# Causal attention with an FP4 feed-forward: pairs of heads in two row tiles of TensorE instead of one

### What is the reference?

```python
# x: (1, 2048, 128); 16 heads of 8; weights scaled by 5.2 to 8
q, k, v = split_heads(ln(x) @ Wq.T, ln(x) @ Wkv.T)      # fp32
sim = einsum('bhid,bhjd->bhij', q * 8 ** -0.5, k)
sim = where(causal_mask, -max, sim)
e = exp(sim - max(sim, -1))
x = x + (einsum('bhij,bhjd->bhid', e, v) / (sum(e, -1) + 1e-8)) @ Wo.T
g, y = fp4_linear(ln(x), w_gate), fp4_linear(ln(x), w_up)   # inner size 352
x = x + fp4_linear(silu(g) * y, w_down)                     # fp4: blocks of 16, inputs and weights
```

### Which lines change?

A head gets 64 partitions of its own: rows step 8 apart, with places 0 to 5 for the products of parts, and 6, 7 and (in the lower or upper 32) 14 for the maxima. The two heads of a pair stand in partitions 0 to 63 and 64 to 127, and their products go to two PSUM banks in turn. A unit is a segment and eight heads (4 units for 8); a score or a probability step fills two banks with 32-row groups of both heads. QP is half as large. The mask on probabilities becomes a zeroing of their exponentials by GpSimd, the maxima are put into QP by a product of the whole unit's QP that is copied back, the ones of KP fill all partitions before the keys are spread, and the scheduler's estimates, ranks and patience are other numbers.

```diff
-UNITS = [(s, g) for s in range(SEGS) for g in range(QUADS)]
+UNITS = [(s, g) for s in range(SEGS) for g in range(OCTS)]      # OCTS = 2
+PARS = (0, 1)
-BANK_SHARE = {"score": 2, "prob": 5}
+BANK_SHARE = {"score": 4, "prob": 4}
-PATIENCE = {"pe": 0.13, "act": 0.58, "vec": 0.03, "pool": 0.19, "sp": 0.07, "dma": 0.0}
-RANK = {"score": -5.81, "max": -20.66, "ffn": 6.82, "weights": 41.99, "setup": (-15.0, -14.0, -13.0, -12.0, -11.0), "proj_v": 5.9,
-        "pv_lag": -0.43}
+PATIENCE = {"pe": 0.12, "act": 0.32, "vec": 0.09, "pool": 0.07, "sp": 1.08, "dma": 0.0}
+RANK = {"score": -1.98, "max": -17.17, "ffn": 22.64, "weights": 116.36, "setup": (-13.96, -14.74, -13.80, -4.60, -1.88),
+        "proj_v": -33.37, "pv_lag": -0.52}
 # DMA: products of parts to their rows
-                    sp.dma_start(dst[r:MAX_ROW:PRODUCTS], parts[:, block_no(b), which[r]]).then_inc(qk_spread[b], 16)
+                    sp.dma_start(dst[r:P:ROW_STEP], parts[:, block_no(b), which[r], 0:block_tiles(b) * P]).then_inc(qk_spread[b], 16)
 # GpSimd
+                elif kind == "zero":
+                    pool.wait_ge(prob_done, exp_no["exp", *a] + 1)
+                    nc.gpsimd.affine_select(out=block, in_=block, compare_op=ALU.is_ge, fill=0.0, base=CORES - 1,
+                                            pattern=[[0, QUAD], [CORES, SUB]], channel_multiplier=-1).then_inc(prob_zeroed, 1)
 # TensorE, scores
                         for h in range(QUAD):
-                            k, head = divmod(h, 2)
-                            mm = pe.matmul(ps[GROUP * h:GROUP * (h + 1), slot, col:col + w], QP[:, 2 * g + k, head, sub * SUB:(sub + 2) * SUB],
-                                           KP[:, 2 * g + k, k0:k0 + w], start=(col == 0), stop=True, skip_group_check=True)
+                            for par in PARS:
+                                rows = slice(HALF_ROWS * par, HALF_ROWS * (par + 1))
+                                mm = pe.matmul(ps[GROUP * h:GROUP * (h + 1), slots[par], col:col + w],
+                                               QP[rows, QUAD * g + h, sub * SUB:(sub + 2) * SUB],
+                                               KP[rows, QUAD * g + h, k0:k0 + w], start=(col == 0), stop=True, skip_group_check=True)
 # TensorE, probabilities (w is n = 16 to 128 columns now, was 2 * n)
-                    for k in range(2):
+                    for h in range(QUAD):
                         for c in range(0, P, GROUP):
-                            mm = pe.matmul(tile[c:c + GROUP, k * w:(k + 1) * w], KP[:, 2 * g + k, kt * P + c:kt * P + c + GROUP],
-                                           QP[:, 2 * g + k, :, subs.start * SUB:subs.stop * SUB],
-                                           start=(k == 0), stop=True, skip_group_check=True)
-                    if on_diagonal(s, kt):
-                        for c in range(0, P, GROUP):
-                            mm = pe.matmul(tile[c:c + GROUP].rearrange("p (h i) -> p h i", h=QUAD)[:, :, 0:SUB],
-                                           ident_b[:, c:c + GROUP], prob_mask[:].rearrange("p (h i) -> p h i", h=QUAD),
-                                           start=False, stop=True, skip_group_check=True)
+                            for par in PARS:
+                                rows = slice(HALF_ROWS * par, HALF_ROWS * (par + 1))
+                                mm = pe.matmul(ps[c:c + GROUP, slots[par], h * w:(h + 1) * w],
+                                               KP[rows, QUAD * g + h, kt * P + c:kt * P + c + GROUP],
+                                               QP[rows, QUAD * g + h, subs.start * SUB:subs.stop * SUB],
+                                               start=(h == 0), stop=True, skip_group_check=True)
 # TensorE, value products: still 128 rows, one step for each of the two heads
                     for h in range(QUAD):
-                        mm = pe.matmul(ps[GROUP * h:GROUP * h + DH + 1, ACC_BANK, P - n:P], V1[:, kt, g * QUAD + h, :],
-                                       probs[:, i % P_RING, h * n:(h + 1) * n], start=(kt == 0),
+                        mm = pe.matmul(ps[GROUP * h:GROUP * h + DH + 1, ACC_BANK, (par + 1) * P - n:(par + 1) * P],
+                                       V1[:, kt, 2 * (QUAD * g + h) + par, :],
+                                       probs[:, i % P_RING, h * n:(h + 1) * n], start=(kt == 0 and par == 0),
                                        stop=(kt == key_tiles(s) - 1), skip_group_check=True)
 # TensorE, maxima
-                        for r in range(GROUPS):
-                            mm = pe.matmul(ps[MAX_ROW:MAX_ROW + 3, b, r * P:(r + 1) * P], neg_parts[:, a[0], :, r],
-                                           ident_b[:], start=True, stop=True, skip_group_check=True)
+                        mm = pe.matmul(bank, ident_b[:], QP[:, QUAD * g:QUAD * (g + 1), s * P:(s + 1) * P],
+                                       start=True, stop=True, skip_group_check=True)
+                        for par in PARS:
+                            rows = HALF_ROWS * par + GROUP
+                            heads = ps[rows:rows + GROUP, b].rearrange("p (h i) -> p h i", i=P)
+                            for r in range(GROUPS):
+                                mm = pe.matmul(heads[:, :, r * GROUP:(r + 1) * GROUP], neg_parts[:, u, GROUPS * par + r],
+                                               ident_b[:].rearrange("p (h i) -> p h i", i=GROUP),
+                                               start=False, stop=True, skip_group_check=True)
```

More of the change, by code:

```diff
@@ L48 @@
 QUAD = 4
-QUADS = HEADS // QUAD
+OCTS = PAIRS // QUAD
+HALF_ROWS = P // 2
 PARTS_MAX = 4
@@ L55 @@
 PRODUCTS = len(Q_PARTS)
-MAX_ROW = 2 * DH * PRODUCTS
+ROW_STEP = 8
+MAX_COLS = (6, 7, 14)
 ONES_BY_VEC = 3
@@ L187, in whole_in_bank, with users @@
     return b in SPLIT_ON_VEC[1:]
+def users(step):
+    if step[0] == "score":
+        return [("red", *step[1:], par) for par in PARS]
+    if step[0] == "prob":
+        return [("exp", *step[1:], par) for par in PARS]
+    return [("down", step[1])] if step[0] == "down_0" else [step]
 def stages(step):
@@ L195, in stages @@
         bank = score_banks(UNITS[u][0])[j]
[L196 to L202, removed]
+        return ("pe", 0.215 + 0.11 * sum(diag for *_, diag, _ in bank)),
+    if kind == "red":
+        return ("vec", 0.6),
+    if kind == "prob":
+        return ("pe", max(0.03 + prob_width(UNITS[a[0]][0], a[1]) / 600, 0.3)),
+    if kind == "exp":
+        return ("act", 0.06 + 4 * prob_width(UNITS[a[0]][0], a[1]) / 1180),
+    if kind == "zero":
+        return ("pool", 0.24),
+    if kind == "pv":
+        return ("pe", 0.16 + prob_width(UNITS[a[0]][0], a[1]) / 1200),
     if kind == "quant":
@@ L263, in needs @@
         return part_there + (after("qp_zero") if b == "q" else [])
-    if kind == "score" and eng == "pe":
+    if kind == "score":
         blocks = ["q", bank_chunk(score_banks(UNITS[a[0]][0])[a[1]])]
         return after("ones") + [need for b in blocks for r, _ in spreads(b) for need in after("spread", b, r, extra=DMA_LATENCY)]
+    if kind == "red":
+        return after("score", *a[:2])
     if kind == "max" and eng == "vec":
-        return [need for j in range(len(score_banks(UNITS[a[0]][0]))) for need in after("score", a[0], j)]
+        return [need for j in range(len(score_banks(UNITS[a[0]][0]))) for par in PARS for need in after("red", a[0], j, par)]
+    if kind == "max" and a[0] == 0:
+        return after("neg_zero")
     if kind == "prob":
[L270 to L274, removed]
+        return after("max_T", a[0])
+    if kind == "exp":
+        i = EXPS.index(tuple(a))
+        return after("prob", *a[:2]) + (after("pv", *EXPS[i - P_RING]) if i >= P_RING else [])
+    if kind == "zero":
+        return after("exp", *a)
     if kind == "pv":
-        u, kt = a
+        u, kt, _ = a
         c = kt // TILES
-        return (after("prob", u, kt) + after("proj_v", c) + after("counts", c) +
+        return (after("zero" if on_diagonal(UNITS[u][0], kt) else "exp", *a) + after("proj_v", c) + after("counts", c) +
                 (after("acc", u - 1) if kt == 0 and u > 0 else []))
     if kind == "acc":
-        return after("pv", a[0], key_tiles(UNITS[a[0]][0]) - 1) + ([(("out_T", a[0] - 1), "pe", 0.0)] if a[0] > 0 else [])
+        u = a[0]
+        last = key_tiles(UNITS[u][0]) - 1
+        return after("pv", u, last, PARS[-1]) + ([(("out_T", u - 1, par), "pe", 0.0) for par in PARS] if u > 0 else [])
+    if kind == "out_T" and eng == "pe":
+        return after("acc", a[0])
     if kind == "attn_T" and eng == "pe":
-        return [need for g in range(QUADS) for need in after("out_T", UNITS.index((a[0], g)))]
+        return [need for g in range(OCTS) for par in PARS for need in after("out_T", UNITS.index((a[0], g)), par)]
     if kind == "quant":
@@ L315 @@
 PROBS = [(u, kt) for u, (s, _) in enumerate(UNITS) for kt in range(key_tiles(s))]
+EXPS = [(u, kt, par) for u, kt in PROBS for par in PARS]
```

(92 more changed lines are left out.)

185 lines of the change are left out of this document (97 added, 88 removed).

### What did one profiled run look like?

One profiled execution on the slowest core, in us unless ns is written; L12 is line 12 of the kernel. 1 busy time (PEld: TensorE's weight loads), 2 busy tenths in 40 slices (PEclk: granted clock), 3 DMA queues, 4 the chain that ended last, 5 costly groups with the idle time before them and its releaser, 6 DMA issues.

```text
span 122.9 us, 6332 instructions; the slowest of 8 cores (118.8 to 122.9 us)
## 1 busy us (share of the span) xinstructions
PE 107.1 (87%) x2770; PEld 88.8 (72%) x2770; DVE 90.6 (74%) x287; ACT 69.1 (56%) x151; POOL 42.7 (35%) x104
## 2 busy tenths in 40 slices
PE   3999999699999958888997998988797589999952
PEld 3999698455798736745796786877577479999841
DVE  4789999389898967787998899779474036949600
ACT  4953584553386865555995886779689232120220
POOL 7568192775675200100020020022485805000440
PEclk9999999999999999999999999999999955899995
DMA  2993858767200000000000000000000000000000
GB/s 55 234 287 82 234 157 253 178 198 209 59 5 5 5 3 5 5 5 0 5 5 5 5 0 8 5 8 0 5 5 5 5 0 0 5 0 0 5 21 21
DMA packets 5166, 6.45 MB, mean 52 GB/s; under 512 B 635, under 2 KB 4219, under 8 KB 5139
## 3 DMA queue, kind: packets, MB, share of 16 engines
q1 hardware_dynamic: 4563, 4.74, 13.9%
q0 software_dynamic: 288, 0.79, 2.3%
q10 hardware_dynamic: 288, 0.52, 1.8%
HBM read 1.98 MB, written 0.13 MB: 17 GB/s over the span
## 4 chain that ended last, share of the span: by engine, by line
PE 73%; issue 8%; DVE 5%; DMA 3%; POOL 3%; ACT 2%; SPq 2%; POOLq 0%; ACTq 0%
PE ps L1121 14%; PE ps L1048 14%; PE ps L1079 13%; PE ps L1098 13%; DMA KP<-parts 3%; PE ps L1174 3%; PE ps L1141 3%; PE ps L1084 3%; SPq L742 2%; PE ps L1103 2%; PE ps L1154 2%; PE ps L1189 1%; ACT probs L854 1%; PE ps L1150 1%; PE ps L1135 1%
## 5 line engine op out<-in xcount | busy, mean ns | idle before, releaser
L854 ACT ACTIVATE probs<-ps 128x512 f32<-128x512 f32 (+3 forms) x96 | 40.7, 483 | 13.9 <-PE ps L1103 8.8
L944 DVE TENSOR_REDUCE part_max<-ps 128x1 f32<-128x512 f32 x64 | 40.7, 684 | 8.1 <-PE ps L1084 5.4
L1098 PE MATMUL ps<-QP,KP 128*32 128x256 bf16 (+7 forms) x768 | 33.5, 242 | 1.5 <-issue 0.9
L1079 PE MATMUL ps<-KP,QP 128*32 128x512 bf16 (+1 forms) x320 | 31.9, 360 | 2.8 <-issue 1.7
L1121 PE MATMUL ps<-probs,V 128*9 128x128 f32 (+7 forms) x768 | 32.2, 242 | 2.1 <-ACT probs L854 1.6
L1048 PE MATMUL ps<-ident_b 128*128 128x128 bf16 x370 | 27.0, 236 | 2.0 <-POOL ident_b L767 2.0
L1048 PEld LDWEIGHTS ps<-ident_b 128*128 128x128 bf16 x370 | 25.2, 108 | 3.9 <-POOL ident_b L767 2.0
L1098 PEld LDWEIGHTS ps<-QP,KP 128*32 128x32 bf16 x768 | 21.5, 96 | 4.9 <-ACT probs L854 1.9
L1121 PEld LDWEIGHTS ps<-probs,V 128*9 128x9 f32 x768 | 19.2, 90 | 5.7 <-ACT probs L854 1.8
L1103 PE MATMUL ps<-prob_mask,ident_b 128*32 128x64 bf16 x256 | 16.3, 192 | 1.3 <-issue 1.3
L817 POOL CAST neg_parts<-neg_max 128x4 bf16<-128x4 f32 x8 | 1.5, 187 | 42.2 <-DVE neg_max L952 42.2
(11 more groups left out here) (109 smaller groups left out, 150.6 us busy)
## 6 DMA issues: line engine op xcount, KB each, us to landing
KP<-parts SPq DMA_DIRECT2D x19, 128.0 KB, 3.0
x_sb<-x_keys SPq DMA_DIRECT2D x3, 256.0 KB, 6.5
QP<-parts SPq DMA_DIRECT2D x5, 128.0 KB, 2.7
KP<-parts POOLq DMA_DIRECT2D x5, 128.0 KB, 2.8
wgu_in<-w_gate_up SPq DMA_DIRECT2D x1, 352.0 KB
wa<-w_attn ACTq DMA_DIRECT2D x1, 256.5 KB, 3.9
x_sb<-x_keys ACTq DMA_DIRECT2D x1, 256.0 KB, 6.0
wd_in<-w_down SPq DMA_DIRECT2D x1, 176.0 KB
```

The lines of the kernel that those rows point to most:

```text
L854: nc.scalar.activation(probs[:, i % P_RING, 0:n], ps[:, bank_of[step], 0:n], ACT.Exp).then_inc(prob_done, 1)
L944: ins = nc.vector.tensor_reduce(part_max[:, u, r, slot:slot + 1], filled_bank, AX_X, ALU.max)
L1079: mm = pe.matmul(ps[GROUP * h:GROUP * (h + 1), slot, col:col + w], QP[:, 2 * g + k, head, sub * SUB:(sub + 2) * SUB], KP[:, 2 * g + k, k0: ...
L1098: mm = pe.matmul(tile[c:c + GROUP, k * w:(k + 1) * w], KP[:, 2 * g + k, kt * P + c:kt * P + c + GROUP], QP[:, 2 * g + k, :, subs.start * S ...
```

### How long did it take before?

| what | us |
|---|---|
| median of 3 runs | 122.87 (122.63 to 124.56) |
| profiled execution, slowest core: span | 122.9 |
| spans of the 8 cores | 118.8 to 122.9 |
| TensorE busy (2770 products) | 107.1 |
| TensorE weight loads, overlapping | 88.8 |
| VectorE busy | 90.6 |
| ScalarE busy | 69.1 |
| GpSimd busy | 42.7 |

### What was predicted before the run?

TensorE was taken to bound the attention part, with VectorE capping the gain: last maximum at most 6 us earlier, tail 3 us longer, about 3 us net off 122.9 us. Forecast 120.0 us, range 115.0 to 127.0.

### Did it help?

New time over old: 1.106, so slower.

The changed kernel takes 136.23 us (median of 5, 134.69 to 137.70) beside 124.00 us for the kernel before in the same comparison: a ratio of 1.106, interval 1.087 to 1.126. Each ratio in this document is taken over fast runs alone, in which neither half of the chip ran behind the other, so it can differ by about 1% from the quotient of the medians. The profiled execution took 135.56 us, its slowest core 133.8 us. The other cores have 130.2 to 133.7 us.

A forecast was written before the change was run, and what follows sets the result against it.

The forecast's parts named there:

- TensorE bound the attention part: Attention part: TensorE sets the time, up to 98 us, with VectorE close behind.
- the new layout take 20 us at most off TensorE's chain: TensorE's chain: scores 8.2 and probabilities 8.1 us less, plus savings on masks; some 3 us given back.
- 8.2 us forecast: Scores on TensorE's chain: 16.3 us before, 8.2 us less with two heads side by side streaming half the columns.
- value products keep their time: Value products on TensorE's chain: 17.4 us before, expected to stay unchanged.
- VectorE cap the gain: Attention part: VectorE's reductions stay, so the last maximum, at 81.82 us before, comes at most 6 us earlier.
- the tail behind the last maximum grow by up to 3 us: Last unit, now eight heads: 32 exponentials in 12.7 us, 2 us more, and a less well mixed queue, another 1.
- strongest way to the other side: TensorE: 150 tile-height changes drain 0.17 us each, 25 us back, kernel at 127 us; slower by over 2% had chance 0.29.
- GpSimd's zeroing fit in its idle time: Masks on probabilities, 2.3 us, move to GpSimd, which was busy only 1.54 of 20 us.
- what row tiles do to streaming: Scores and probabilities: with two heads side by side in the array, both stream half the columns.

### Why was the prediction wrong?

The main cause of the slowdown: TensorE ran at the rate at which its instructions arrive, about 3.8 us for each 16 KB, or 256 instructions, and the change raised its products, each with a weight load, from 2770 to 3306. That is 1072 instructions, 4.2 packets, 16 us at that rate. The last value product ended 15.7 us later (112.9 us for 97.2), and 4.8 us came back in the feed-forward behind it, where the granted clock was 0.98 for 0.80: 10.9 us in all between the two profiled executions. Three runs show the cause. The kernel before with its probability products merely split in two, as many instructions and no row tiles, took 140.7 us beside 125.0. The changed kernel with 32 probability products of 32 columns made as 8 of 128, the same columns streamed, took 114.5 us. And with the changes of tile height halved at the same instruction count it took 138.0 us, no better.

The step that failed is a term put at nothing: the prediction counted the columns that TensorE streams and gave its instructions no price. The steps in turn:

- The prediction had TensorE bound the attention part, with VectorE close behind. TensorE did, but not by streaming. The chain of waits of the kernel before held 8.1% "issue" over the span, 13.1% between 34 and 96 us; that share stood among the rows it quoted and got no reason. It was the stops for instructions.
- It had the new layout take 20 us at most off TensorE's chain. Scores gained 5.5 of the 8.2 us forecast (16.3 to 10.8 us). Probabilities gained nothing (16.2 to 17.7), with 32 products a step for 16 over the same heads, and each step followed by a drain.
- It had value products keep their time. They went from 17.4 to 24.5 us on the chain: each step of 128 columns takes 0.34 us for 0.22, since it stands between half-height steps.
- It had VectorE cap the gain, the last row maximum coming at most 6 us earlier. It came 2.4 us earlier, at 79.43 us. VectorE was busy 15.15 us of 60 to 80 us for 17.88 before, so it wasn't the cap.
- It had the tail behind the last maximum grow by up to 3 us. Here the failed step shows in full: up to the last value product the tail went from 15.4 to 33.5 us. It was sized by ScalarE's exponentials, and two things were wrong. The count was one: 27 exponentials stood behind the last maximum before, 16 of the last unit and 11 left over from the one ahead, but for the kernel after only the last unit's 32 were counted, and 47 stood there, 15 of them left over. The engine was the other: exponentials were busy 19.0 of the 33.5 us, so ScalarE wasn't what held the tail. What is left behind the last maximum is probabilities and value products, the part with the most instructions for its columns: 1125 products with their weight loads are 8.8 packets, 33 us at 3.8 us each (measured: nine spacings from 78.0 to 111.7 us, 3.7 us each), where 523 were 4.1 packets and 15.5 us. The larger backlog has a price of its own: with wide probability products the 47 exponentials stood in a tail of 22.9 us, still 7.5 more than before.
- Its strongest way to the other side was 150 changes of tile height at 0.17 us. Its own terms there don't give the 127 us it names: 25 us back for 20 saved and 3 for the longer tail are 131. Drains exist, 119 at 0.12 us, and the sign came out as in that sentence, but by luck, since they weren't what set the time: with 60 of them taken out nothing changed, and with all of them left in and the instructions cut the kernel gained. Drains become the cost once instructions are few: with mask products in half-height tiles (181 changes) the kernel before took 133.7 us beside 125.0, and with wide products, which bring 180 changes of tile width, 130.4 beside 124.6. The Trainium skill's "TensorEngine Tiling (Array Packing)", Key Properties, says that changing the tiling mode drains TensorE; the 0.34 us for 0.22 agree, for height and for width.
- It had GpSimd's zeroing fit in its idle time. It did: 64 at 263 ns each, 15.9 us busy. TensorE waited for it 1.9 us in all in the kernel after, and 0.5 us in the one with wide products.

The granted clock of the profiled core was half, 1.2 GHz for 2.4, from 45.6 to 52.4 us, from 90.0 to 100.2 and from 110.4 to 113.9, and TensorE had been less busy ahead of it (15.37 us of 60 to 80 us, 18.59 in the kernel before). That is no main cause either: packets came 4.1 and 3.9 us apart in the second stretch, and 3.4 to 4.4 elsewhere, and the kernel with split products was slower still at a mean clock of 0.96.

Right in the prediction was what row tiles do to streaming: a score step filled two banks in 0.23 us where it had filled one in 0.21 (another step of the same tiles behind it in both). With instructions out of the way this shows: 114.5 us with row tiles, 130.4 without, at ratios of 0.922 and 1.047 to the kernel before, though part of those 12% can belong to the larger unit, the moved masks or the scheduler's numbers.

Not settled: why a packet takes 3.8 us. Its own 1.1 us isn't it, and TensorE starts again only some 1.3 us after it ends (packet from 70.2 to 71.4, restart at 72.87; from 74.6 to 75.6, restart at 76.78). Nor is it known where the other 13 of the 22 us of drains went that the half-height masks added; some 7 us can have gone into stops that vanished, as "issue" on the chain fell from 10.0 to 2.6 us.

### What carries over to other kernels?

Count instructions as well as columns: where TensorE stops in the middle of a step, with "issue" on its chain and the stops a constant count of instructions apart, the stream is the limit, and packing the work into more and narrower products costs time even where it streams fewer columns. Before splitting a product across column tiles, see whether one product of the full width streams the same columns; but keep neighbouring steps in one tile shape, or each change costs 0.12 us. A unit of work twice as large is paid behind the last reduction, so size that tail by all the work that stands there, leftovers of the unit ahead included, and by the engine with the least slack, its instructions included.

### What did the runs show of the hardware?

- TensorE's instructions come in blocks of 16 KB, 256 of them; over a dense stretch the slowest core of none of seven kernels took less than 3.8 us a block (3.7 on other cores), 15 ns an instruction, 30 ns a product with its weight load. The shortest single spacing was 3.2 us.
- A change of tile width (32 to 128 columns at 128 rows) costs the same 0.11 to 0.12 us as one of height (128 to 64 rows): 0.33 for 0.22 us.
- The two costs didn't add up in full: 181 drains of 0.12 us, 22 us, cost the kernel before 9 us, while its "issue" fell by 7 us. The likely reason, argued and not shown, is that a drain in a block that would have waited for instructions is free.
- Eight products of 64 x 128 tiles, two at work at a time, take the 0.33 to 0.35 us that 32 products of 64 x 32 tiles, eight at a time, need for the same columns.
